# Graph attention by edge gathers, and by dense weights over resident node rows

**Trace summary.** One profiled execution on the slowest core, in us unless ns is written; L12 is line 12 of the kernel. 1 busy time (PEld: TensorE's weight loads), 2 busy tenths in 40 slices (PEclk: granted clock), 3 DMA queues, 4 the chain that ended last, 5 costly groups with the idle time before them and its releaser, 6 DMA issues.

```text
span 908.8 us, 14847 instructions
## 1 busy us (share of the span) xinstructions
PE 692.2 (76%) x3136; PEld 539.2 (59%) x3137; DVE 432.6 (48%) x1126; ACT 398.1 (44%) x1085; POOL 501.0 (55%) x610
## 2 busy tenths in 40 slices
PE   4999157797878786877879696849706999999970
PEld 3767146586657675766767575735305676767640
DVE  5998324555545353544546464568096222222220
ACT  4332455364445455554555444327401454444430
POOL 5000676677767777776767776111004577777750
PEclk9999687898889899998979797979757999999995
DMA  5342576566656666665666666229952477767758
GB/s 187 115 140 89 155 197 173 163 181 174 167 164 170 181 171 180 170 188 160 187 174 172 173 172 174 61 94 360 348 217 71 81 126 131 129 126 129 126 84 243
DMA packets 58539, 147.74 MB, mean 163 GB/s; under 512 B 8917, under 2 KB 18757, under 8 KB 58121
## 3 DMA queue, kind: packets, MB, share of 16 engines
q0 software_dynamic: 35456, 107.63, 47.4%
q1 hardware_dynamic: 22968, 37.16, 11.8%
q10 hardware_dynamic: 80, 2.56, 0.9%
HBM read 118.97 MB, written 33.47 MB: 168 GB/s over the span
## 4 chain that ended last, share of the span: by engine, by line
PE 50%; DVE 12%; another core or an unknown queue 12%; issue 9%; DVEq 5%; DMA 4%; SPq 2%; POOL 2%; ACT 1%; POOLq 0%; ACTq 0%
PE ps L690 25%; PE ps L808 9%; PE ps L818 8%; PE ps L644 4%; DVE S L1153 4%; PE ps L800 2%; DMA xn_table<-xn 1%; POOL rows L488 1%; DVEq L1153 1%; DVEq L331 1%; PE ps L793 1%; DVE acc L1160 1%; SPq L416 1%; DVE junk L1072 1%
## 5 line engine op out<-in xcount | busy, mean ns | idle before, releaser
L690 PE MATMUL ps<-rows,S 128*128 128x257 f32 x1568 | 379.0, 405 | 123.3 <-DVE S L1153 116.1
L690 PEld LDWEIGHTS ps<-rows,S 128*128 128x128 f32 x1568 | 317.0, 204 | 185.1 <-DVE S L1153 119.3
L488 POOL DMA_INDIRECT rows<-node_table,idx x316 | 329.2, 1042 | 93.5 <-issue 88.9
L890 ACT ACTIVATE E<-sdst_b,rows 128x128 f32 x784 | 237.5, 387 | 245.3 <-issue 105.1
L1160 DVE TENSOR_TENSOR acc<-acc,ps 128x514 f32 x99 | 67.9, 685 | 204.7 <-remote 108.7
L1153 DVE SCALAR_TENSOR_TENSOR S<-node_id,dstT,Wt 128x128 f32<-128x128 f32 x392 | 111.4, 345 | 8.9 <-issue 6.5
L1147 DVE SCALAR_TENSOR_TENSOR Wt<-E 128x512 f32<-128x512 f32 x98 | 67.8, 692 | 53.1 <-issue 39.9
L808 PE MATMUL ps<-W_e,xgT 128*128 x352 | 84.7, 384 | 0.0
L818 PE MATMUL ps<-W_e,hidT 128*128 x176 | 82.8, 593 | 0.6 <-ACT hidT L988 0.6
L477 POOL COPY idx<-srcT 128x4 int32 (+1 forms) x79 | 17.4, 220 | 118.5 <-DMA node_table<-rows 82.0
L587 POOL DMA_INDIRECT result<-y,si x44 | 70.7, 1606 | 18.4 <-POOL gi L535 9.2
(11 more groups left out here) (192 smaller groups left out, 502.4 us busy)
## 6 DMA issues: line engine op xcount, KB each, us to landing
W_e<-in_L_ffn_W_dram SPq DMA_DIRECT2D x16, 512.0 KB, 6.4
node_table<-rows SPq DMA_DIRECT2D x20, 258.0 KB, 2.6
result<-acc SPq DMA_DIRECT2D x20, 256.0 KB, 4.9
xn_table<-xn SPq DMA_DIRECT2D x20, 256.0 KB, 5.5
rows<-node_table,idx POOLq DMA_INDIRECT x316
x_all<-in_x_dram SPq DMA_DIRECT2D x19, 256.0 KB, 3.0
out_dram<-result SPq DMA_DIRECT2D x1, 2500.0 KB, 16.2
out_dram<-result ACTq DMA_DIRECT2D x1, 2500.0 KB, 17.9
```

The lines of the kernel that those rows point to most:

```text
L488: nc.gpsimd.indirect_dma_start(out=rows[:, r, c, :], out_offset=None, in_=table, in_offset=bass.IndirectOffsetOnAxis(ap=idx[:, r, c:c + 1] ...
L690: m = pe.matmul(ps_agg[q][:, a, 0:HALF], S[:, w, c, :], rows[:, r, c, a * HALF:(a + 1) * HALF], start=(c == 0), stop=(c == GC - 1))
L890: m = nc.scalar.activation(e[:, q, c, :], sdst_b[:, bass.ds(tile * P, P)], ACT.Exp, bias=bias, scale=scale)
```

**Starting point.**

- median of 3 runs: 908.92 us (904.66 to 911.42)
- the profiled execution's own time: 910.56 us
- its span: 908.8 us
- granted clock, mean: 0.89
- busy over the span: PE 692.2, DVE 432.6, ACT 398.1, POOL 501.0 us

**Task.**

```python
def _L0_gnn_ref(nodes, edge_index, W, b_w, a, b_a):
    h = nodes @ W + b_w
    src, dst = edge_index
    s_dst = h @ a[:512];  s_src = h @ a[512:]
    e = jax.nn.leaky_relu(s_dst[dst] + s_src[src] + b_a, negative_slope=0.2)
    w = jnp.exp(e)
    denom = jax.ops.segment_sum(w, dst, num_segments=2500)
    alpha = w / denom[dst]
    return jax.ops.segment_sum(alpha[:, None] * h[src], dst, num_segments=2500)

x = x + _L0_gnn_ref(_layernorm(x), edge_index, ...)
x = x + _L0_ffn_ref(_layernorm(x), ...)   # 8 experts 512 -> 256 -> 512 with gelu, each node goes to its best 2
```

**Patch.** Nothing is gathered for the edges and no node table is stored. The rows of all nodes stay in SBUF as a high and a low float32r part. The destinations are taken in 20 tiles of 125 nodes, each in five banks of 25. For a bank, five chunks of 128 edges are turned into two one-hot matrices: the source's low seven bits (POOL, 128 columns) and the pair (destination in the bank, source's tile), 500 columns (DVE). Their product on PE counts, in PSUM, the edges of each pair of nodes. ACT adds the two scores of all 2500 x 125 pairs of nodes and takes the exponential of what DVE's leaky ReLU leaves; DVE multiplies by the counts. The weights are split into a high part (ACT) and a low part (POOL subtracts), and PE multiplies them with the rows, 20 source tiles times three products. The denominator is a product with ones of DVE's sum of the weights over the source tiles. Residual, second layer norm, transposes and logits of a tile run in the same loop, one tile later. A loop that adds further rounds of five chunks to a bank runs only where a bank needs more. In the code, `t`, `i` count tiles, `s` is the buffer and `h` the source tile.

```diff
-    table = nc.dram_tensor("node_table", [NTN, ROW], F32).ap()
+    NB = 5;  BD = TN // NB;  BW = BD * NT;  SLOTS = 5      # 125-node tiles: BD 25, BW 500
...
 POOL
-                for c in range(GC):
-                    nc.gpsimd.indirect_dma_start(out=rows[:, r, c, :], ..., in_=table, ...)
+            def digits_of(c, k, keys, los, ones, keys_done, los_done, at, ones_done):
+                nc.gpsimd.tensor_copy(los, lo_e[:, bass.ds(c, SLOTS)]).then_inc(los_done, 1)
+                nc.gpsimd.tensor_tensor(keys, kd[:, bass.ds(c, SLOTS)],
+                                        kbase[:, bass.ds(k, 1)].to_broadcast([P, SLOTS]), ALU.subtract).then_inc(keys_done, 1)
+                pool.wait_ge(los_done, at)
+                pool.sem_inc(lo_free, 1)
+                for j in range(SLOTS):
+                    m = nc.gpsimd.tensor_scalar(ones[:, j, :], lo_id[:, :], los[:, j:j + 1], None, ALU.is_equal)
+                m.then_inc(ones_done, 1)
+            def lookups(t):
+                bank_words(pool, bank_regs, first_ch, t, NB)
+                for b in range(NB):
+                    if not (isinstance(t, int) and t < 1):
+                        pool.wait_ge(cnt_ok, NB * t - NB + b + 1)
+                    digits_of(..., NB * t + b, key[:, b, :], lo_s[:, b, :], one_lo[:, b, :, :], ...)
+            def low_S(t, s):
+                pool.wait_ge(S_hi_ok, t + 1)
+                nc.gpsimd.tensor_tensor(pairs_of(S_lo[:, s, :, :]), pairs_of(z[:, s, :, :]),
+                                        pairs_of(S_hi[:, s, :, :]).bitcast(F32), ALU.subtract).then_inc(S_lo_ok, 1)
+            lookups(0)
+            with pool.Fori(0, NT // 2 - 1) as m:
+                for s in range(2):
+                    lookups(2 * m + s + 1)
+                    low_S(2 * m + s, s)
...
 PE
-            def sums(q, w, r):
-                for c in range(GC):
-                    for a in range(2):
-                        m = pe.matmul(ps_agg[q][:, a, 0:HALF], S[:, w, c, :], rows[:, r, c, a * HALF:(a + 1) * HALF], ...)
+            def counts(t):
+                if not (isinstance(t, int) and t < 1):
+                    pe.wait_ge(S_ok, t)
+                for b in range(NB):
+                    pe.wait_ge(one_lo_ok, NB * t + b + 1)
+                    pe.wait_ge(one_d_ok, NB * t + b + 1)
+                    count(ps_cnt[:, b, :], one_lo[:, b, :, :], one_d[:, b % 3, :, :]).then_inc(cnt_ok, 1)   # SLOTS products
+                done, end, more = some_more(pe, more_regs, t)
+                with pe.If(more > 0):
...
+            def neighbours(t, s, h0, h1):
+                three = [(S_hi, rows_hi), (S_lo, rows_hi), (S_hi, rows_lo)]
+                if h0 == 0:
+                    pe.wait_ge(S_lo_ok, t + 1)
+                    if not (isinstance(t, int) and t < 2):
+                        pe.wait_ge(x1_ok, t - 1)
+                for h in range(h0, h1):
+                    for k, (a, r) in enumerate(three):
+                        m = pe.matmul(ps_agg[s][0:TN, :], a[:, s, h, :], r[:, h, :], ...)
+            def dst_tile(i, s):
+                counts(i + 1)
+                neighbours(i, s, 0, NT // 2)
+                normal_T(i - 1, 1 - s)
+                neighbours(i, s, NT // 2, NT)
+                logits(i - 1)
+                pe.wait_ge(dsum_ok, i + 1)
+                pe.matmul(ps_den, dsum[:, s, :], one[:, :], start=True, stop=True).then_inc(agg_ok, 1)
...
 ACT
+            def edge_sums(t, s, h0, h1):
+                for h in range(h0, h1):
+                    m = nc.scalar.activation(z[:, s, h, :], sdst_b[:, bass.ds(TN * t, TN)], ACT.Identity,
+                                             bias=s_all[:, 0, h:h + 1])
+            def edge_weights(t, s):
+                act.wait_ge(leak_ok, t + 1)
+                nc.scalar.activation(pairs_of(z[:, s, :, :]), pairs_of(z[:, s, :, :]), ACT.Exp).then_inc(z_ok, 1)
+            def high_S(t, s):
+                act.wait_ge(S_ok, t + 1)
+                nc.scalar.activation(pairs_of(S_hi[:, s, :, :]), pairs_of(z[:, s, :, :]), ACT.Copy).then_inc(S_hi_ok, 1)
+            def rstd2_of(t, s):          # Ln, then Exp with scale -0.5, of one column
+            def dst_tile(i, s):
+                edge_sums(i + 2, s, 0, NT // 2)
+                rstd2_of(i - 1, 1 - s)
+                edge_sums(i + 2, s, NT // 2, NT)
+                high_S(i + 1, 1 - s)
+                edge_weights(i + 2, s)
+                xnT_of(i - 1)
...
 DVE
+            def columns(cols, keys):
+                for c in range(SLOTS):
+                    m = nc.vector.tensor_scalar(cols[:, c, :], col_id[:, :], keys[:, c:c + 1], None, ALU.is_equal)
+            def bank_columns(t, b):
+                dve.wait_ge(key_ok, NB * t + b + 1)
+                if b >= 3:
+                    dve.wait_ge(cnt_ok, NB * t + b - 2)
+                columns(one_d[:, b % 3, :, :], key[:, b, :]).then_inc(one_d_ok, 1)
+            def leak(t, s):              # z = max(SLOPE * z, z), one operation over 2500 columns
+            def weigh(t, s):             # z = min(z, FINITE) * counts, one operation over 500 columns for each bank
+            def split(t, s):             # dsum = sum of z over the 20 source tiles
+            def x1_of(t, s):             # reads ps_den and ps_agg: xr = xr + bias + sums / denominator
+            def dst_tile(i, s):
+                x1_of(i - 1, 1 - s)
+                bank_columns(i + 1, 3)
+                stats2_of(i - 1, 1 - s)
+                bank_columns(i + 1, 4)
+                aggr2_of(i - 1, 1 - s)
+                more_columns(i + 1)
+                weigh(i + 1, 1 - s)
+                leak(i + 2, s)
+                xn2_of(i - 1, 1 - s)
+                for b in range(3):
+                    bank_columns(i + 2, b)
+                split(i + 1, 1 - s)
```

More of the change, by code:

```diff
@@ L29, in gnn_moe_kernel @@
     CJ = -(-CH // P)
[L30 to L40, removed]
+    NCH = CJ * P
+    TN = N // NT
+    NB = 5
+    BD = TN // NB
+    BW = BD * NT
+    SLOTS = 5
+    NBANK = NT * NB
+    assert NT * TN == N and NB * BD == TN and BW <= 512 and NBANK <= P
     NX, F = W1.shape[0], W1.shape[2]
@@ L101, in gnn_moe_kernel @@
[L101 to L104, removed]
-        layer.close()
[L106 to L112, removed]
@@ L134, in gnn_moe_kernel @@
[L134 to L142, removed]
+        rows_hi = sg("rows_hi", [P, NT, D], F32R, first)
+        rows_lo = sg("rows_lo", [P, NT, D], F32R, first)
@@ L219, in gnn_moe_kernel, with x_of, row_of, pairs_of @@
         ps_edge = ps_h[1]
+        ps_mm, ps_win = psT[0], [t[0:1, NCH:NCH + P] for t in psT[0]]
         ps_d = [ps[3], ps[2], ps[4], ps[5], ps[7]]
[L221 to L224, removed]
-        ps_x, ps_hT, ps_hid, ps_y = ps[0], ps[1], [ps[2], ps[3]], [ps[4], ps[5]]
[L227 to L236, removed]
+        assert 4 * len(ps_d) - 4 <= NT - 2 and NT <= 4 * len(ps_d) and NCH + P <= 512
+        ps_cnt = ps_all[:, 0:NB, 0:BW]
+        ps_agg = [ps[5], ps[6]]
+        ps_more = ps[7][:, 0:BW]
+        ps_xnT = ps[7][:, 0:KT * TN]
+        ps_log = ps[7][0:TN, KT * TN:KT * TN + NX]
+        ps_den = ps[7][0:TN, KT * TN + NX:KT * TN + NX + 1]
+        assert NB <= 5 and KT * TN + NX + 1 <= 512
+        ps_sum, ps_inv, ps_share = ps[5], ps[6], ps[7]
+        ps_x, ps_hT, ps_hid, ps_y = ps[0], ps[1], [ps[2], ps[3]], [ps[4], ps[5]]
+        def x_of(u, s, j):
+            return x_last[:, :] if isinstance(u, int) and 2 * u + j == NT - 1 else xring[:, 2 * s + j, :]
+        def row_of(t, rows):
+            return rows[:, bass.ds(t, 1), :].rearrange("p t d -> p (t d)")
+        def pairs_of(tile):
+            return tile.rearrange("p h d -> p (h d)")
         ld_x = [[sem(f"ld_x{s}{j}") for j in range(2)] for s in range(2)]
@@ L284, in expert_in, with over_dst_tiles, run @@
                                       skip_runtime_bounds_check_because="the table's words are built so")
[L286 to L294, removed]
+        def over_dst_tiles(step):
+            def run(eng):
+                for i in range(2):
+                    step(i, i)
+                with eng.Fori(1, NT // 2 - 1) as m:
+                    for s in range(2):
+                        step(2 * m + s, s)
+                for i in range(NT - 2, NT):
+                    step(i, i % 2)
+            return run
         def over_tiles(eng, regs, step):
@@ L327, in rounds_in, with bank_words, chunk_at, some_more @@
             return eng.snap(more + ROUNDS_MIN)
[L329 to L348, removed]
+        def bank_words(eng, regs, table, t, n):
+            eng.load(regs, table[0:1, bass.ds(NB * t, n)])
+        def chunk_at(value):
+            return nc.s_assert_within(value, 0, NCH - SLOTS, skip_runtime_bounds_check_because="the table's words are built so")
+        def some_more(eng, regs, t):
+            eng.load(regs[0:1], more_ch[0:1, bass.ds(NB * t, 1)])
+            eng.load(regs[1:2], more_ch[0:1, bass.ds(NB * t + NB, 1)])
```

(168 more changed lines are left out.)

713 lines of the change are left out of this document (317 added, 396 removed).

**Forecast.** The prediction took PE (21.4 us) and DVE (20 us), not fully overlapped, to bound a tile at 24.5 us. Features 93 + first weights 28 + 20 tiles 490 + tail 7 + routing and experts 252 = 870 us, range 805 to 965.

**After the run.** Run time went up by 1.8%.

| | before | after |
|---|---|---|
| median | 907.49 us (904.66 to 911.62) | 924.21 us (921.96 to 928.31) |
| ratio to before, 95% interval | 1 | 1.0182 [1.0157, 1.0208] |
| the profiled execution's own time, its span | 910.56, 908.8 us | 919.58, 917.9 us |
| features, up to the first work for the edges | 95.5 us | 103.5 us |
| end of the last sums over neighbours (after: with the last denominators) | 597.0 us | 658.6 us |

The changed kernel is slower by 1.8%. Nothing happened behind the logits. Up to the logits the profiled execution takes 10.9 us longer: the first work for the edges starts 8.0 us later, and the edges with the second normalisation take 564.1 us in place of 561.2. Less 1.8 us behind the logits, this is the difference of 9.1 us between the two spans.

What follows compares the result with a forecast made beforehand.

Steps and rivals of the forecast that it cites:

- POOL, put at 16 us a tile: POOL's work for each of the 20 node tiles: put at 16 us, with no terms listed.
- The pace was forecast at 24.5 us: Each node tile in the loop: 24.5 us, with 3 us added because PE and DVE do not overlap fully.
- forecast at 490 us: All 20 node tiles of the new loop, at 24.5 us a tile: 490 us.
- put at 93 us for the features and 28 us for the first tile's weights: Ahead of the 20 tiles: features end near 93 us; first tile's weights pass ACT, DVE and POOL, about 28 us.
- PE, put at 21.4 us a tile: PE per tile: 60 products 13.8 us, 25 count products at most 5.6, transposes, logits and branches about 2.
- DVE, put at 20 us a tile: DVE per tile: 25 one-hot blocks 7.5 us, three passes over 2500 numbers 8.4, 512-wide operations about 4.
- The quick form of the comparison: DVE's one-hot blocks of 500 columns: if tensor_scalar's quick form holds, about 0.3 us each, 7.5 us a tile.
- The rival of the prediction: DVE's int16 columns slow, or slowed by POOL: 0.65 us each, 29 us a tile, about 970 us; no separate chance.
- POOL and DVE might disturb each other, on the columns: Part of the slow-columns case: POOL's work on the same memory slows DVE's quick form, 0.65 us a column block.
- Routing and experts: The work behind the gate's logits: stays as it was, 252 us.
- the last tile's 7 us: The tail of the last tile, after the 20 tiles and before routing and experts: 7 us.

**Why the time rose where a fall was predicted.**

**The main cause.** The change took the gathers away and made POOL's arithmetic the pace of the new loop. One tile of 125 nodes costs POOL 26.2 us: 25 one-hot blocks of 128 columns in five banks, about 18.3 us with their small copies; the subtraction of the weights' high part, 5.5 us; and about 2.4 us in which one block stands still while DVE's leaky ReLU runs. From 103.5 to 620.2 us POOL is busy for 514.2 of 516.7 us. Three runs show that POOL is the limit. With POOL's subtraction left out the kernel took 854.42 us, 8.2% under the changed one. With one of five one-hot blocks moved from POOL to DVE, nothing left out, it took 876.69 us, 5.8% under it and 4.1% under the kernel before. With 5.0 us a tile of DVE's work left out it took 925.39 us, 0.5% under it, which is within the intervals. (Each ratio is against runs of the kernel before on the same chip, which the changed kernel exceeds by 1.8%.)

**Why that made the kernel slower.** From the first work for the edges to the last gate logits the kernel before took 561.2 us in its profiled execution, 501.5 of it for the gathers and sums and 59.7 for the separate second normalisation and the logits. The changed kernel takes 564.1 us: 45.8 us until the first sums begin, 509.3 us for the sums of 20 tiles, 9.0 us for the last tile's logits. The joined normalisation gives back 50.7 us. The filling of the loop costs 45.8 us, and the sums take 7.8 us more than the gathers and sums did, together 53.6. Ahead of that the first work for the edges starts 8.0 us later, as the features now make a high and a low part of the rows, and what stands behind the logits takes 1.8 us less.

**POOL, put at 16 us a tile: the step that failed.** It was a guess that no row of POOL's arithmetic stood behind, and it left POOL far from the limit. A one-hot block takes POOL 0.59 us at least, and the 25 of them are 14.9 us by themselves; the small copies, the subtraction and the hold come on top, 26.2 us in all. The same block takes DVE 0.27 us. The pace was forecast at 24.5 us, set by PE and DVE with 3 us for what they do not overlap. Measured are 25.9 us, the mean of the 19 distances between tiles, and 23.7 us once a fifth of the one-hot blocks is moved from POOL to DVE: PE and DVE could keep the forecast pace, and POOL could not. The sums of all tiles were forecast at 490 us and took 509.3.

**The start of the loop, put at 93 us for the features and 28 us for the first tile's weights.** The first sums over neighbours were expected at 121 us and began at 149.3 us. 10.5 of these 28.3 us lie ahead of POOL's first block. ACT's high part of the rows, 11.0 us of new work for which DVE waited 18.1 us, stood in no term; how much of the 10.5 us is its doing was not tried. The other 17.8 us are the filling, 45.8 us in place of 28: POOL, whose first block starts at 103.5 us, makes the one-hots of tiles 0 and 1, 40 us, before it subtracts for tile 0. That is again POOL's arithmetic, for which the prediction had no row. The whole miss of 47.9 us, 917.9 against 870, is 10.5 + 17.8 + 19.3 (sums) + 2.0 (last tile) - 1.7 us (routing and experts). Since POOL has hardly a gap from its first block on, an earlier subtraction alone would hardly have moved the end; this last point is argued and was not tried.

**PE, put at 21.4 us a tile.** Its terms held: 24 projections in 5.50 us gave 229 ns for a product, and the 60 products took 13.9 to 14.7 us in the usual tile. A count took 0.21 us where the input was ready (15 in 3.21 us). PE waits, and the granted clock is below full: 0.93 in the stretch from 300 to 400 us. In the same stretch it was 1.00 with POOL's subtraction or DVE's leaky ReLU left out, 0.98 with the fifth block moved, and 0.95 with the subtraction moved to DVE.

**DVE, put at 20 us a tile.** It was busy for about 24 us, 91.72 of 100. The quick form of the comparison held for the int16 columns, 0.31 us each. The rival of the prediction, slow columns at 0.65 us and 970 us (its own terms, 29 us a tile, add up to 960), did not happen. The sum over the source tiles took 5.0 us and not 2.8, but it cost nothing, as the kernel without it shows. The prediction did name that POOL and DVE might disturb each other, on the columns. There it was small but for one block, which took 5.2 us in place of 0.33; in the usual tile it happened elsewhere. DVE's leaky ReLU, with both inputs in SBUF, stopped POOL (a kernel without it took 875.37 us, and POOL's bank 3.20 in place of 5.38 us), and POOL's subtraction stopped DVE's sum of bias and residual (3.5 us against 0.75 with no subtraction on POOL). The Trainium skill, page "SBUF — State Buffer", section "Who interferes with whom", says that a VectorE instruction with two SBUF inputs contends with a GpSimd instruction that reads SBUF, that the ports the two share are an exclusive lock, and that the order of issue decides who blocks. This case's traces agree in both directions: a block of 3.06 us on POOL (0.59 at least) under DVE's 2.97 us, and 3.3 us on DVE (0.75 alone) under POOL's 5.5 us. The prediction's sum took the terms of the two engines as separate; for the subtraction and the leaky ReLU they are not.

**The low part on POOL.** It does not pay there: with the subtraction made by DVE the kernel took 905.32 us, 2.7% under the changed one. It does not help much on DVE either: DVE's 2.75 us then hold POOL (a copy of 0.2 us stood for 2.62), DVE is busy for 92.49 of 100 us, and a tile takes 25.3 us. Left out, with PE and ACT waiting for the high part alone, it was worth 75 us.

**Routing and experts** at 252 us and the last tile's 7 us were near: 9.0 us from the last sums to the logits, then 250.3 us.

**What to carry to other kernels.**

Give every engine of a new loop its own sum from measured rows, above all the engine that had only DMA to issue before; where no row has its arithmetic, let the range carry it. Here the engine that was busy for 99.6% set the pace, though another stood at 92%. What tells two such engines apart is taking work from each: 5.0 us less on DVE gave nothing, while five blocks less on POOL gave 5.8%. Count the filling of a new loop too, here 45.8 us before the first sums. Count an operation of VectorE with both inputs in SBUF against GpSimd too, and a long one of GpSimd against VectorE, there even against a comparison with one input.

**What the runs showed of the hardware.**

- A comparison with a scalar operand over 128 columns of bf16 took POOL 594 ns at the least and DVE 0.27 us; a subtraction over 2500 columns of float32 took POOL 5.5 us and DVE 2.75 us.
- DVE and POOL hold one another: POOL's block of 0.6 us stood for 3.06 us under DVE's 2.97 us with two SBUF inputs; DVE's operation of 0.73 us stood for up to 4.17 us under POOL's subtraction. DVE's sum over the source tiles (one SBUF input, 5.0 us) did not stretch POOL's blocks: 2.92 us for the five beneath it, as for five with DVE idle.
- Under DVE's columns POOL's five blocks took 3.54 us in place of 2.92, a far smaller effect. The other way round the hold was whole where it happened: one of DVE's column blocks, with one input in SBUF, began just behind the start of POOL's subtraction (168.96 us, 5.44 us long) and took 5.2 us in place of 0.33. The five of that bank:

```profile
169.30 6.32 DVE L1171 TENSOR_SCALAR one_d<-col_id,key 128x500 bf16<-128x500 int16 x5
```

- DVE's sum over 2500 numbers in groups of 20, read at a distance of 125, took 5.0 us, 2.0 ns for each number, where the leaky ReLU over the same 2500 took 2.7 to 3.0 us.
- ACT loaded its table twice in each tile, 1283 ns each, ahead of the logarithm and again ahead of the exponential of one column. ACT was busy for 55.87 of 100 us, and this was not the limit.
